# The fourth mixture's block results are scattered by token beside the blocks and read back in three plain transfers

## The edit

S3's results no longer pass through ys. Each token's home, a row number in a new DRAM tensor yt in the order of the tokens, is scattered to home_of at the same places as the token's row in xsc; rows that no token fills get a number behind the tokens' part. Beside the blocks SyncE loads the lists of homes (five blocks to a semaphore, in front of blocks 8, 9, 11 and 13), and GpSimd scatters each block's result rows from its slot in yg to yt. VectorE writes the block's results into these 8 slots instead of ysb, and ScalarE's stores of S3 go away, as do S3's last placing steps for the gathers. When all scatters have landed, SyncE reads yt back in three transfers of four tiles, and the combine steps of S3, two tiles at a time, move to the last places beside D3. xsc has 8 tiles of spare rows more.

```diff
 UNITS = CAP // P
-ROWS = (E * UNITS + SMALL) * P
+ROWS = (E * UNITS + 2 * SMALL) * P
 AHEAD_T, AHEAD_F, SLOTS, XSLOTS = 3, 2, 8, 6
 GY, YSLOTS = 8, 4
+HOMES = 5
...
         xsc = nc.dram_tensor("xsc", (ROWS, D), F32).ap()
+        home_of = nc.dram_tensor("home_of", (ROWS, 1), U32).ap()
+        yt = nc.dram_tensor("yt", (2 * GT * P + ROWS, D), F32).ap()
         ys = nc.dram_tensor("ys", (BIG * BS + SMALL * P, D), F32).ap()
...
         yg = sb("yg", 2 * GY * D)
+        blk_home, prow = sb("blk_home", 2 * NBLK, U32), sb("prow", 2)
         xnS = sb("xnS", T)
...
         AT = [hb, sS]
+        home, nowhere = posg[1], midx[:, 0:ROWS // P]
+        yl = [sS[:, 0:2 * CN], sS[:, 2 * CN:4 * CN], sgM[:, :]]
         zacc = [sb(f"zacc{n}", CN) for n in range(2)]
...
         s_g = [sem(f"s_g{n}") for n in range(GY)]
+        s_home, s_sent = s_b2d, sem("s_sent")
+        s_bh, BH0 = s_ys, 16 * 3 * NBLK // YSLOTS
+        s_y3, Y30 = s_g, [16 * 2 * 3 * len(range(n, GT, GY)) for n in range(GY)]
+        s_yl, YL0 = s_fill, (16, 16, 32)
...
             return slice(lo, lo + width(n))
+        def y3_before(n):
+            return sum(16 * tiles(k) for k in range(n % GY, n, GY))
+        def y3_slot(n):
+            return yg[:, n % GY * BS:n % GY * BS + width(n)]
...
-                after(e, M["ye"], NBLK * u.i)
+                after(e, M["ye"], NBLK * (u.i + (u is D3)))
             for t in range(CT):
...
                     act_block_first(e, g, n + AHEAD_F)
-                if 0 <= n - 1 < NBLK:
+                if 0 <= n - 1 < NBLK and g is not S3:
                     act_block_store(e, g, n - 1)
...
             e.tensor_scalar(rmap[g.p][:, :], bsum[:, :], float(P), None, ALU.mult).then_inc(M["map"], 1)
+            if g is S3:
+                return
             e.scalar_tensor_tensor(out=delta[:, 0:E], in0=base[:, 0:E], scalar=-float(BS), in1=first, op0=ALU.mult,
...
             e.wait_ge(M["y"], b + 1)
-            after(e, s_ys[b % YSLOTS], 16 * (b // YSLOTS))
-            e.tensor_tensor(three(ysb[b % YSLOTS][:, 0:width(n)], D), three(bank[2 + b % 2][:, 0:width(n)], D),
+            if g is S3:
+                if n == 0:
+                    e.wait_ge(M["x"], GT * S3.i)
+                if n >= GY:
+                    e.wait_ge(s_y3[n % GY], Y30[n % GY] + y3_before(n))
+                to = y3_slot(n)
+            else:
+                after(e, s_ys[b % YSLOTS], 16 * (b // YSLOTS))
+                to = ysb[b % YSLOTS][:, 0:width(n)]
+            e.tensor_tensor(three(to, D), three(bank[2 + b % 2][:, 0:width(n)], D),
                             rows_of(ws[(g.w0 + n) % SLOTS][:, w:w + D], tiles(n), D), ALU.add).then_inc(M["ye"], 1)
...
+            def row_of(t, k):
+                if g is S3:
+                    return yl[t // CT][:, (k * CT + t % CT) * D:(k * CT + t % CT + 1) * D]
+                return yg[:, (t % GY * 2 + k) * D:(t % GY * 2 + k + 1) * D]
             for t in ts:
-                y, m = t % GY * 2 * D, g.order[t]
-                e.wait_ge(s_g[t % GY], 32 * (g.i * (2 if t % GY < GT - GY else 1) + t // GY + 1))
-                e.scalar_tensor_tensor(out=x[:, g.tile(m)], in0=yg[:, y:y + D], scalar=pw[g.p][:, m:m + 1],
+                m = g.order[t]
+                if g is S3:
+                    e.wait_ge(s_yl[t // CT], YL0[t // CT] + 16)
+                else:
+                    e.wait_ge(s_g[t % GY], 32 * (g.i * (2 if t % GY < GT - GY else 1) + t // GY + 1))
+                e.scalar_tensor_tensor(out=x[:, g.tile(m)], in0=row_of(t, 0), scalar=pw[g.p][:, m:m + 1],
                                        in1=x[:, g.tile(m)], op0=ALU.mult, op1=ALU.add).then_inc(M["xa"], 1)
             for t in ts:
-                y, m = t % GY * 2 * D + D, g.order[t]
+                m = g.order[t]
                 yield
                 e.wait_ge(M["xa"], GT * g.i + t + 1)
-                e.scalar_tensor_tensor(out=x[:, g.tile(m)], in0=yg[:, y:y + D],
+                e.scalar_tensor_tensor(out=x[:, g.tile(m)], in0=row_of(t, 1),
                                        scalar=pw[g.p][:, NT + m:NT + m + 1], in1=x[:, g.tile(m)],
...
             e.memset(ones16[:, :], 1.0)
-            e.memset(bigs[:, E:E + 1], 0.0)
+            e.memset(bigs[:, E:E + 1], SMALL / 2)
             e.wait_ge(s_ld[0], 16)
...
             e.tensor_scalar(offs[:, 0:E], cst("iota", 0, E), float(CAP), None, ALU.mult)
+            e.tensor_scalar(prow[:, 0:1], bank[0][:, 0:1], 1.0, None, ALU.mult)
+            e.tensor_scalar(prow[:, 1:2], bank[0][:, 0:1], float(ROWS // P), float(2 * GT * P), ALU.mult, ALU.add)
             e.tensor_scalar(upto[:, :], jrow[:, :], bank[0][:, 0:1], None, ALU.is_gt).then_inc(s_setup, 1)
...
             if p in LOGITS_A1:
+                e.wait_ge(s_home, 32)
                 yield from top2_steps(e, S3.parts[LOGITS_A1[p]])
...
+        def dve_home(e):
+            e.wait_ge(M["x"], GT * S2.i)
+            for k in range(2):
+                to = gd[:, k * GT:(k + 1) * GT].rearrange("p (m t) -> p m t", m=PARTS)
+                at_ = jrow[:, 0:2 * GT].rearrange("p (m k t) -> p m k t", m=PARTS, k=2)[:, :, k, :]
+                i = e.tensor_scalar(to, at_, float(P), prow[:, 0:1], ALU.mult, ALU.add)
+            i.then_inc(s_set, 1)
+            e.wait_ge(s_set, 8)
+            e.tensor_copy(home[:, :], gd[:, 0:2 * GT])
+            e.tensor_scalar(nowhere, jrow[:, 0:ROWS // P], prow[:, 1:2], None, ALU.add).then_inc(s_set, 1)
         def dve_beside_s2(e, n):
+            if n == 3:
+                dve_home(e)
             if 1 <= n < FB + 3:
...
-        COMBINE_D3 = {7: (0,), 9: (1,), 11: (2, 3), 13: (4,), 15: (5,), 17: (6, 7), 19: (8, 9, 10, 11)}
+        COMBINE_D3 = {13: (0, 1), 14: (2, 3), 15: (4, 5), 16: (6, 7), 17: (8, 9), 18: (10, 11)}
             if j in COMBINE_D3:
-                for t in COMBINE_D3[j]:
-                    dve_combine(e, S3, (t,))
+                dve_combine(e, S3, COMBINE_D3[j])
...
+        def pool_homes(e, lo, hi):
+            if lo == 0:
+                e.wait_ge(s_home, 32)
+            for i in range(lo, hi):
+                t, k = i // 2, i % 2
+                e.wait_ge(M["posu"], S3.parts[t // CT].nth_posu)
+                e.indirect_dma_start(home_of[:, :], at(posu[S3.p], t, k), home[:, k * GT + t:k * GT + t + 1],
+                                     None).then_inc(s_sent, 16)
+        def pool_blocks_home(e, lo, hi):
+            for n in range(lo, hi):
+                e.wait_ge(s_bh[n // HOMES], BH0 + 16 * HOMES)
+                e.wait_ge(M["ye"], S3.first + n + 1)
+                for t in range(tiles(n)):
+                    e.indirect_dma_start(yt[:, :], bass.IndirectOffsetOnAxis(ap=blk_home[:, 2 * n + t:2 * n + t + 1], axis=0),
+                                         y3_slot(n)[:, t * D:t * D + D], None).then_inc(s_y3[n % GY], 16)
         def pool_gather(e, g, lo=0, hi=2 * GT, beat=None):
...
             pool_rstd(e, S3.parts[1])
+            pool_homes(e, 0, 2 * CT)
             pool_a1_end(e, 2)
+            pool_scatter(e, S3, 2 * CT, 4 * CT)
             pool_rstd(e, S3.parts[2])
-            pool_scatter(e, S3, 2 * CT)
+            pool_homes(e, 2 * CT, 4 * CT)
+            pool_scatter(e, S3, 4 * CT)
+            pool_homes(e, 4 * CT, 6 * CT)
             pool_a1_end(e, NC - 1)
+            pool_blocks_home(e, 0, 2)
             pool_rstd(e, D3.m)
-            pool_gather(e, S3, beat=beat_d3)
+            pool_blocks_home(e, 2, NBLK)
...
         FIRST_X = 4
+        HOME_LOADS = {8: 0, 9: 1, 11: 2, 13: 3}
...
                 if g is S3:
+                    if n in HOME_LOADS:
+                        i = HOME_LOADS[n]
+                        if i == 0:
+                            e.wait_ge(s_sent, 16 * 2 * GT)
+                        for k in range(i * HOMES, (i + 1) * HOMES):
+                            at_ = (big_at if is_big(k) else small_at)[nth(k)]
+                            e.dma_start(blk_home[:, 2 * k:2 * k + tiles(k)],
+                                        home_of[bass.ds(at_, width(k)), :].rearrange("(p t) o -> p (t o)", p=P)).then_inc(s_bh[i], 16)
                     load_x_block(e, g, n, rows(n))
...
             sync_blocks(e, S2)
+            e.wait_ge(s_set, 9)
+            e.dma_start(home_of.rearrange("(p r) o -> p (r o)", p=P), nowhere).then_inc(s_home, 16)
             sync_blocks(e, S3)
             sync_dense(e, D3)
+            for n in range(GY):
+                e.wait_ge(s_y3[n], Y30[n] + y3_before(NBLK + (n - NBLK) % GY))
+            for m in range(PARTS):
+                a = m * 2 * CN
+                e.dma_start(yl[m].rearrange("p (a d) -> p a d", d=D),
+                            yt[a:a + 2 * CN, :].rearrange("(a p) d -> p a d", p=P)).then_inc(s_yl[m], 16)
             def store(t, n):
```

More of the change, by code:

```diff
@@ L2391, in beat_first_pairs @@
             after(e, C["PV"], 2 * t)
-        def beat_d3(e, t):
-            e.wait_ge(F["h"], D3.j0 + min(t + 2, 2 * E))
         def gpsimd_program(e):
```

## What the kernel has to compute

```python
def _L1_ffn_ref(x, W1, b1, W2, b2, Wg, bg):
    xt = x.reshape(-1, d)
    gate_logits = xt @ Wg.T + bg
    w, idx = jax.lax.top_k(gate_logits, K)          # K = 2 of E = 8
    w = jax.nn.softmax(w, axis=1)
    h = jax.nn.relu(jnp.einsum('td,ehd->eth', xt, W1) + b1[:, None, :])   # H = 256
    y = jnp.einsum('eth,eoh->eto', h, W2) + b2[:, None, :]
    comb = (jax.nn.one_hot(idx, E, dtype=xt.dtype) * w[..., None]).sum(axis=1)
    out = jnp.einsum('eto,te->to', y, comb)

x = x + 0.5 * _L0_ffn_ref(_layernorm(x), ...)
x = x + _L0_attn_ref(_layernorm(x), ...)
x = x + 0.5 * _L0_ffn_ref(_layernorm(x), ...)
x = x + 0.5 * _L1_ffn_ref(_layernorm(x), ...)
x = x + _L1_attn_ref(_layernorm(x), ...)
x = x + 0.5 * _L1_ffn_ref(_layernorm(x), ...)
```

## Baseline

| what | value |
|---|---|
| median of three runs | 1018.0 us |
| the profiled execution's own time | 1021.19 us |
| its span | 1019.1 us |
| TensorE matmul, busy | 929.7 us (91%) |
| VectorE, busy | 783.7 us (77%) |
| ScalarE, busy | 565.7 us (56%) |
| GpSimd, busy | 459.0 us (45%) |
| gathers yg<-ys, 96 of them, mean | 994 ns |
| scatters xsc<-xnS, 96 of them, mean | 998 ns |

### Profiler output for the unedited kernel

The page is one execution under the profiler, slowest core; times in us unless marked ns, Lnnn a source line. Parts: engine busy times, 40 slices in busy tenths (PEclk is TensorE's granted clock), DMA queues, the critical chain, the costliest instruction groups (busy, mean ns, idle before and its releaser), DMA issues.

```text
span 1019.1 us, 17822 instructions
## 1 busy us (share of the span) xinstructions
PE 929.7 (91%) x4996; PEld 711.8 (70%) x4996; DVE 783.7 (77%) x3201; ACT 565.7 (56%) x1329; POOL 459.0 (45%) x538
## 2 busy tenths in 40 slices
PE   4989978999999998985999999989999999999992
PEld 2668856777787777865897577865666767667972
DVE  5874999999999999999355877446788787777343
ACT  3527754455545545542575553777666767664640
POOL 2630169898667857866001755003612041042044
PEclk9989965555555555555799999999999999999996
DMA  9965603000330000002577313640100000005852
GB/s 308 312 216 170 189 24 143 14 14 14 71 35 8 14 1 4 14 5 89 174 218 238 108 59 112 208 142 26 40 4 1 2 22 1 2 23 174 260 149 69
DMA packets 65184, 93.67 MB, mean 92 GB/s; under 512 B 12336, under 2 KB 43200, under 8 KB 64960
## 3 DMA queue, kind: packets, MB, share of 16 engines
q1 hardware_dynamic: 47424, 71.55, 23.4%
q0 software_dynamic: 6144, 12.60, 4.3%
q10 hardware_dynamic: 11520, 8.39, 2.6%
HBM read 69.94 MB, written 28.86 MB: 97 GB/s over the span
## 4 chain that ended last, share of the span: by engine, by line
PE 49%; DVE 22%; POOL 4%; issue 3%; ACT 2%; DMA 1%; SPq 0%; ACTq 0%; POOLq 0%; DVEq 0%
PE bank L831 11%; DVE vb L1910 8%; DVE sg L1912 7%; PE bank L816 5%; PE bank L434 5%; PE bank L447 4%; PE bank L391 3%; PE bank L581 3%; PE bank L806 3%; PE bank L800 3%; POOL yg L2320 2%; PE bank L403 2%; PE bank L567 2%; PE bank L550 2%; PE bank L422 1%
## 5 line engine op out<-in xcount | busy, mean ns | idle before, releaser
L2320 POOL DMA_INDIRECT yg<-ys,posg x96 | 95.5, 994 | 126.2 <-issue 63.9
L1910 DVE MAX8 vb<-sg 128x8 f32<-128x256 f32 x384 | 143.1, 410 | 0.0
L1940 POOL TENSOR_SCALAR vb<-sS,vb 128x256 f32<-128x256 f32 x126 | 116.1, 934 | 54.0 <-DVE vb L1910 54.0
L2304 POOL DMA_INDIRECT xsc<-xnS,posu x96 | 95.8, 998 | 44.0 <-issue 22.0
L581 PEld LDWEIGHTS bank<-kn,qn 128*128 128x128 f32 x512 | 114.5, 327 | 1.5 <-ACT qn L1196 1.5
L581 PE MATMUL bank<-kn,qn 128*128 128x17 f32 x512 | 108.7, 354 | 1.0 <-ACT qn L1196 1.0
L1190 ACT ACTIVATE hb<-sS,negm 128x256 f32<-128x256 f32 x128 | 58.0, 503 | 87.4 <-POOL negm L2336 86.0
L1912 DVE MATCH_REPLACE8 sg<-vb,sg 128x256 f32<-128x256 f32 x256 | 102.4, 406 | 0.0
L434 PE MATMUL bank<-xbT,ws 128*128 128x256 f32 (+1 forms) x480 | 100.9, 348 | 0.5 <-DVE hbM L1761 0.5
L1946 POOL TENSOR_TENSOR hb<-vb,hb 128x512 f32<-128x512 f32 x63 | 80.1, 1272 | 37.8 <-ACT hb L1190 27.7
L391 PE MATMUL bank<-xnT,ws 128*128 128x512 f32 x192 | 92.5, 611 | 0.8 <-ACT xnT L1004 0.8
(11 more groups left out here) (245 smaller groups left out, 1923.1 us busy)
## 6 DMA issues: line engine op xcount, KB each, us to landing
ws<-tab_m SPq DMA_DIRECT2D x48, 450.0 KB, 4.3
ws<-tab_m SPq DMA_DIRECT2D x56, 321.0 KB, 3.8
xsc<-qn SPq DMA_DIRECT2D x3, 2048.0 KB, 15.9
xb<-xsc SPq DMA_DIRECT2D x48, 128.0 KB, 4.4
ys<-ysb ACTq DMA_DIRECT2D x48, 128.0 KB, 3.3
pk<-packed SPq DMA_DIRECT2D x1, 3209.0 KB, 10.7
tab_m<-packed SPq DMA_DIRECT2D x5, 512.0 KB, 11.8
ws<-packed SPq DMA_DIRECT2D x8, 256.0 KB, 4.6
```

What stands on the lines that cost most here:

```text
L1910: e.max(m8s[:, m:m + 8], s).then_inc(A["tk"], 1)
L1940: i = e.tensor_scalar(msk[:, n * S:n * S + S], sS[:, s:s + S], m[:, n, TOPK - 1:TOPK], None, ALU.is_ge)
L2304: e.indirect_dma_start(xsc[:, :], at(posu[g.p], t, k), xnS[:, g.tile(t)], None).then_inc(s_sc, 16)
L2320: e.indirect_dma_start(yg[:, y:y + D], None, ys[:, :], at(posg[g.p], g.order[t], k)).then_inc(s_g[t % GY], 16)
```

## Forecast, written ahead of the run

GpSimd's gathers bounded the end before; afterwards VectorE's combine chain from 994.5 ends near 1008, plus about 1.2 us issuing stores and 6.95 us tail: span near 1016, about 3 us less. Predicted 1015.0 us, range 1010.5 to 1019.5.

## Measured

The kernel needs nearly the same time, 0.22% more.

The changed kernel takes 1023.1 us (median of 42 runs, 1018.3 to 1026.1) against 1020.3 us before (42 runs, 1016.2 to 1028.6). The ratio is 1.0022, with a 95% interval of 1.0011 to 1.0032: slower, by 2.8 us between the medians and by 2.2 us by the ratio. The profiled execution took 1027.0 us, 3.9 above its median, where the one of before was 0.9 above its own; so the two profiles lie further apart (span 1025.0 against 1019.1 us) than the medians.

What follows compares the result with a forecast made beforehand.

Steps and rivals of the forecast that it cites:

- the scatters of homes beside the first block loads: Beside block 8's load: the last eight homes start at 925.4, end near 935.5, land near 938; results scattered from about 944.5.
- The tail of 6.95 us: After the last combine step: 6.95 us for the store and the end of the program, kept after the change.
- The crowded combine steps: Last six places on VectorE: 24 combine steps of 0.38 us, 9 us, with four 1.1 us additions between, ending near 1008.
- The smaller delays of TensorE: Fourth mixture: a 2.7 us stall, about 1.5 us of slot waits, perhaps 1 us back; TensorE ends near 1003, from 1000.0.
- the reciprocal deviation of the last dense stage: D3's, behind two blocks' result scatters on GpSimd: slips from 946 to about 951; ScalarE stalls 2.7 us, TensorE behind it.
- blocks that wait for their slots: Last blocks of the fourth mixture: remaining 28 result scatters end near 986, so waiting for slots costs about 1.5 us more.
- VectorE's shorter placing: At 928 to 932 us: about 2.5 us less work on VectorE, giving perhaps 1 us back.
- 1.24 us between two gathers: GpSimd's end before the change: 24 gathers, 1.24 us apart, which the change takes out of the end.
- The path named for a slower kernel: Slot and list waits hold TensorE 8 us and the crowded combine follows, giving 1021 us; chance of slower 0.12.

## Review

### Why the prediction was wrong

The prediction was 1015.0 us, faster, with a range up to 1019.5; measured were 1023.1 us against 1020.3 before, a ratio of 1.0022 (1.0011 to 1.0032).

- **The main cause, and the step that failed: the scatters of homes beside the first block loads.** The prediction let the last eight scatters of homes land about 2 us behind their issue, near 938 us, and put their effect on other transfers at nothing, without a reason. They landed at up to 952 us, 14.9 us behind their issue, and the loads of the blocks issued among them took up to 16.9 us in place of at most 5.2. TensorE started the blocks' second products 15.6 us later than before, of which 2.65 us were there before the first of these loads, and ended 18.8 us later (forecast: 3). With only these eight scatters left out (the results of four tiles then go astray), the changed kernel took 1012.5 us: ratio 0.9920 (0.9891 to 0.9949) to the kernel before in place of 1.0022, which is 10.4 us, give or take 3 us. In the profiles, counted from the first load to TensorE's end, the eight scatters cost 11.6 us.
- **Why they are slow.** Each writes 128 numbers of 4 bytes into a tensor in which the numbers of neighbouring places touch. Eight such scatters added to the kernel before made its block loads land after up to 13.1 us and gave 1023.8 us. The same eight with whole rows of 512 bytes gave 1016.7 us, and with single 4-byte elements 512 bytes apart 1016.5 us, loads landing within 5.1 and 4.9 us. So it is neither the number of transfers, nor the size alone, nor the packing alone (whole rows touch too), but small writes close together. The Trainium skill, page "DMA: Bandwidth & Descriptors", section Specifications, says that below 512 bytes the engine does read-modify-write. By that rule alone the spaced elements should have been as slow as the packed ones; the runs do not bear that out. Packed writes that fall into the same piece of memory at once would explain both, but no run shows what happens inside the memory, so this stays a guess.
- **The tail of 6.95 us was taken for the store.** The prediction kept it for the changed kernel and added 1.2 us for issuing four stores. Before, the stores had landed at 1014.0, and the end waited for GpSimd's DRAIN, an instruction at the program's end, up to 1018.9. With GpSimd's last transfer at 1000.8 and its drain over at 1008.6, the changed kernel ended 3.7 us behind its last addition. Eight scatters of whole rows, added to the kernel before at 850 us where nobody waits for a transfer, brought the end of its drain from 9.1 to 3.4 us behind the last gather and its time to 1015.6 us (ratio 0.9933, 0.9911 to 0.9955). The mean of the three kernels with eight added scatters that delayed nothing is 0.9943, or 5.8 us; the profile of before shows 4.9. So some 5 us of the kernel before are drain.
- **The crowded combine steps were priced too high.** The prediction took 0.38 us an addition, which is the pitch of a pair where the second addition waits for the first. With two tiles at a time the second works beside the first: two additions start 0.52 us apart from the next two, 0.26 us each. The 24 of them cost VectorE 6.3 us and not 9. VectorE was still the last engine, 2.5 us behind TensorE (forecast: 5).
- **The smaller delays of TensorE were right in mechanism, their sum in part by luck.** The prediction had ScalarE stall 2.7 us for the reciprocal deviation of the last dense stage. In the changed kernel the blocks were late and no stall shows; with the last homes left out ScalarE waited 2.7 us at 952.0 to 954.7. It had 1.5 us for blocks that wait for their slots; TensorE stood 1.6 us for them. That TensorE needed 3.2 us more than before behind the first block's second product, near the forecast of 3 for all delays, is luck: the stall was missing, and the half clock at the start of the stretch had come in its place, 0.9 us on the first eight products alone. The 1 us that it gave back for VectorE's shorter placing fits what was seen without the last homes: the second product came 0.8 us sooner after the first load than before. Its 1.24 us between two gathers is 1.26 in the rows, and nothing hangs on it.
- **The path named for a slower kernel was another.** It was that waits for slots and for the lists of homes hold TensorE for 8 us. TensorE waited 1.6 us for slots; what held it were the blocks' own loads.
- **The sum, in the profiles.** The forecast span was 1016.2 us by its terms, the measured one 1025.0. TensorE ended 15.8 us later than forecast: 2.65 us from before the stage's first load, 13.0 us up to the second product, 0.2 us behind it. VectorE ended 2.5 us behind TensorE in place of 5, and the tail with its stores was 3.7 us in place of 8.15, so 7.0 us came back: 8.8 us in all. Split by the ratios of the runs on a time of 1021 us, the change is -5.8 us for the drain, -2.3 us for the plain reads and the combine steps in place of the last gathers (0.9943 to 0.9920, less than the intervals can tell from nothing), and +10.4 us for the packed scatters of homes. These three add up to the measured ratio by the way they are formed, and so do not test it. The larger fill at the start, measured alone, gave 0.9994 (0.9972 to 1.0016).

### What to carry to other kernels

A scatter of single numbers into a packed tensor is small in bytes only: where it runs beside loads that somebody waits for, give every number a row of its own (512 bytes apart was enough here); to carry it in a row that is scattered anyhow may do as well, but was not tried. When transfers on GpSimd are the last thing in a kernel, look for its drain in the rows of the program's end before the time behind the last store is called fixed. And take work off the end only after asking what its preparation, here the homes, will run beside.

### What was not expected of the hardware

- Beside the last eight packed scatters, of 512 bytes each, the transfer engines moved 55 GB/s in place of 339 (936 to 938 us) at a busy share of 1.21, nearly all of it recorded for the packets of the loads. Even with no load beside them, at 853 to 862 us, the first eight took 4.4 to 8.7 us to land; scatters of whole rows took 2.2 to 5.4 us beside the blocks' loads.
- GpSimd's drain behind its last indirect transfer took 9.1 us before and 9.0 us with the larger fill, both with 192 such transfers; 2.9, 2.9, 2.9 and 3.4 us in the four with 200; 6.8 and 7.8 us with 216 and 224. The kernels with 200 also have one more wait at SyncE's end. So the number of transfers is not shown to be what counts, and what sets the length stays open.
- TensorE's granted clock was 1.00 up to 938 us. It was 0.50 (1.2 GHz) from 940 to 946 and again, after 0.98 in 948 to 950, from 950 to 956 us, each time after or while TensorE stood without work for 3.4 to 3.9 us. The first block's eight second products took 1.92 us at it, in place of 1.05.
